# Gating the experts' linear input instead of their values, with one accumulator in layer 1

**Profile.** The page is one execution under the profiler, slowest core; times in us unless marked ns, Lnnn a source line. Parts: engine busy times, 40 slices in busy tenths (PEclk is TensorE's granted clock), DMA queues, the critical chain, the costliest instruction groups (busy, mean ns, idle before and its releaser), DMA issues.

```text
span 231.7 us, 3405 instructions; the slowest of 8 cores (212.5 to 231.7 us)
## 1 busy us (share of the span) xinstructions
PE 211.5 (91%) x1294; PEld 149.9 (65%) x1294; DVE 120.5 (52%) x283; ACT 69.5 (30%) x130; POOL 29.4 (13%) x39
## 2 busy tenths in 40 slices
PE   1899999946999699999999999999999997999992
PEld 1689788643654487887775566777766564656650
DVE  0220499699688346122267667311277548844454
ACT  2430330552224253111102144821132432344430
POOL 4300322331000120000000142000001206000110
PEclk9999999985599955755559999979999999999999
DMA  4999999700000000000000000000000000000000
GB/s 68 282 273 309 321 293 316 279 3 1 0 0 4 0 0 0 3 0 0 0 0 4 0 0 0 3 0 3 0 0 0 3 0 1 11 3 0 4 0 11
DMA packets 5647, 12.72 MB, mean 55 GB/s; under 512 B 1664, under 2 KB 2432, under 8 KB 5632
## 3 DMA queue, kind: packets, MB, share of 16 engines
q1 hardware_dynamic: 5632, 12.52, 18.1%
HBM read 12.38 MB, written 0.13 MB: 54 GB/s over the span
## 4 chain that ended last, share of the span: by engine, by line
PE 74%; DVE 16%; issue 3%; ACT 2%; POOL 2%; DMA 1%; SPq 0%; DVEq 0%; POOLq 0%
PE bank L610 27%; PE bank L642 13%; PE bank L667 9%; PE bank L535 5%; PE bank L669 4%; PE bank L593 4%; DVE prod L875 3%; DVE prod L851 3%; PE bank L512 2%; PE bank L498 2%; DVE scores L856 2%; POOL rstd L1086 2%; DMA centre_sb<-in_centre 1%; PE bank L503 1%; DVE hidden L981 1%
## 5 line engine op out<-in xcount | busy, mean ns | idle before, releaser
L610 PE MATMUL bank<-square_then_plain,weights 64*128 64x256 f32 x236 | 74.5, 450 | 0.9 <-DVE hidden L974 0.4
L611 PE MATMUL bank<-square_then_plain,weights 64*128 64x256 f32 x236 | 74.8, 451 | 0.0
L766 ACT ACTIVATE silu<-bank 128x512 f32<-128x512 f32 (+1 forms) x60 | 35.3, 590 | 98.5 <-PE bank L610 98.5
L974 DVE TENSOR_TENSOR hidden<-silu,bank 128x512 f32<-128x512 f32 (+1 forms) x60 | 39.9, 674 | 45.3 <-ACT silu L766 39.3
L610 PEld LDWEIGHTS bank<-square_then_plain,weights 64*128 64x128 f32 x236 | 46.2, 213 | 18.2 <-issue 9.8
L611 PEld LDWEIGHTS bank<-square_then_plain,weights 64*128 64x128 f32 x236 | 46.2, 213 | 0.0
L642 PE MATMUL bank<-hidden,weights 128*64 128x256 f32 x236 | 37.1, 410 | 1.8 <-DVE hidden L981 1.5
L667 PEld LDWEIGHTS bank<-lam_v_turned,toeplitz 128*128 128x128 f32 x128 | 22.4, 248 | 7.2 <-issue 6.9
L667 PE MATMUL bank<-lam_v_turned,toeplitz 128*128 128x16 f32 x128 | 24.9, 311 | 0.0
L642 PEld LDWEIGHTS bank<-hidden,weights 128*64 128x64 f32 x236 | 13.5, 139 | 14.5 <-issue 5.7
L981 DVE TENSOR_TENSOR hidden<-hidden,bank 128x512 f32<-128x512 f32 (+1 forms) x20 | 13.2, 660 | 17.4 <-PE bank L593 17.2
(11 more groups left out here) (124 smaller groups left out, 197.6 us busy)
## 6 DMA issues: line engine op xcount, KB each, us to landing
weights<-in_f_chunks SPq DMA_DIRECT2D x14, 384.0 KB, 16.9
toeplitz<-in_toep SPq DMA_DIRECT2D x4, 768.0 KB, 13.0
conv_weights<-in_conv SPq DMA_DIRECT2D x3, 576.0 KB, 10.0
prod<-in_sel SPq DMA_DIRECT2D x1, 456.0 KB, 6.1
conv_weights<-in_conv SPq DMA_DIRECT2D x1, 384.0 KB, 11.3
conv_weights<-in_conv SPq DMA_DIRECT2D x1, 288.0 KB, 4.8
weights<-in_f_chunks SPq DMA_DIRECT2D x1, 288.0 KB, 15.2
X<-in_x SPq DMA_DIRECT2D x1, 128.0 KB, 2.8
```

The costliest lines, as they stand in the source:

```text
L610: silu_side = pe.matmul(p1[i % 2][:, to], W[lower, s, UP:UP + PART], plain[lower, g], start=True, stop=True)
L611: linear_side = pe.matmul(p3[i % 2][:, to], W[upper, s, UP:UP + PART], plain[upper, g], start=True, stop=True)
L766: act.activation(S[:, i % 2, 0:n], p1[i % 2][:, 0:n], ACT.Silu).then_inc(silued, 1)
L974: dve.tensor_tensor(HB[:, i % HB_DEPTH, 0:n], S[:, i % 2, 0:n], p3[i % 2][:, 0:n], ALU.mult).then_inc(made, 1)
```

**Starting point.**

- time, median of 3: 233.19 us (233.19 to 233.54)
- profiled execution, its own time: 233.5 us
- span of the slowest core (core 5) in it: 231.7 us
- spans of cores 0 to 7: 230.8, 230.9, 231.0, 230.5, 226.9, 231.7, 212.5, 226.1 us
- mean granted clock of cores 0 to 7: 0.879, 0.881, 0.881, 0.879, 0.900, 0.882, 0.966, 0.899
- busy: PE, PEld (weight loads), DVE, ACT, POOL: 211.5, 149.9, 120.5, 69.5, 29.4 us
- chain that ended last: PE 74%, DVE 16%, issue 3%, ACT 2%, POOL 2%

**Task.**

```python
# layer 0: 16 experts of 128 hidden units; layer 1: 8 experts of 682
probs = softmax(tokens @ router)
gates = top-2 of probs, normalised to sum 1, zero elsewhere        # n x e
h1 = einsum('nc,ehc->neh', tokens, w1)
h3 = einsum('nc,ehc->neh', tokens, w3)
h = silu(h1) * h3                                                  # silu side * linear side
y = einsum('neh,ech->nec', h, w2)
out = einsum('ne,nec->nc', gates, y)
t = t + out
```

**Modification.** Pairs are told apart by `on_hidden`: the first 4 pairs of layer 0 and the pairs of the rests of layer 1 (now first in their layer, not last) are gated on their hidden values as before. For all others VectorE multiplies the token's input by the spread gates of two pairs' experts at once (`gate_input`: 128 x 512, each half of the partitions its own expert's gate), and the linear side of `up` takes that product as its input. The weights are laid out so that one expert's linear side lies in the lower and the other's in the upper partitions; both `up` results of a pair lie in one tile of two banks, silu sides in the inner blocks. In layer 1 all pairs accumulate in one bank; `weigh`, `keep_spread`, `add_y` and `sum_y` are gone. The selector grows from 912 to 1424 columns, is loaded for 32 rows only and later, and is copied by ScalarE later.

```diff
+ON_HIDDEN = (4, MIXED_PAIRS)
+GATINGS = ((("x", 0), ("h", 0), ("h", 1), ("x", 1), ("h", 2), ("h", 3)),
+           (("x", 0), ("h", 0), ("x", 1), ("h", 1)))
...
 def chunks_of(f, q):
+    if f == 0:
+        return [2 * q, 2 * q + 1]
+    if q < MIXED_PAIRS:
+        return [c for c in (E1 * FULL1 + 2 * q, E1 * FULL1 + 2 * q + 1) if c < CHUNKS1]
+    return [2 * (q - MIXED_PAIRS), 2 * (q - MIXED_PAIRS) + 1]
+
+def on_hidden(f, q):
+    return q < ON_HIDDEN[f]
...
-    add(A, ("select",), 0.9, const, (A, "square", 0, IMAGES - 1))
+    add(A, ("select",), 1.4, late, clear, (A, "keep_v", 0))
...
+        for q in range(ON_HIDDEN[f]):
+            hidden(q)
+        for kind, n in GATINGS[f]:
+            sp = then("spread", P, ("spread_gate", f, g, kind, n), 0.3, go, last.get("spread_used"))
+            if kind == "h":
+                u = add(V, ("gate", f, g, n), 0.33 * len(chunks_of(f, n)), mults[pair_index(f, g, n)], sp)
+            else:
+                u = add(V, ("gate_x", f, g, n), 0.66, c, sp)
+            gated[kind, n] = last["spread_used"] = u
+        for q in range(ON_HIDDEN[f]):
+            down(q)
+        for q in range(ON_HIDDEN[f], PAIRS[f]):
+            hidden(q)
+            down(q)
...
+    gated_x = sb("gated_x", [PART, 2, IMAGES, X_BLOCKS, 2, PIX])
+    pu = [ctx.enter_context(nc.psum_tensor(f"up{i}", [PART, 2, BANK], F32)) for i in range(2)]
+    up_blocks = lambda i: pu[i % 2][:, :, :].rearrange("p b (h n) -> p (b h) n", n=PIX)
+    silu_block, linear_block = (2, 1), (0, 3)
...
             def up(f, g, q):
+                if on_hidden(f, q):
+                    linear_in = plain[:, g]
+                else:
+                    pe.wait_ge(gate_applied, gating_index(f, g, "x", x_block(f, q)) + 1)
+                    linear_in = gated_x[:, f, g, x_block(f, q), expert_pair(f, q) % 2]
                 for b, c in enumerate(chunks):
-                    s, to = FIRST_SLOT[f] + c, slice(b * PIX, (b + 1) * PIX)
-                    silu_side = pe.matmul(p1[i % 2][:, to], W[lower, s, UP:UP + PART], plain[lower, g], start=True, stop=True)
-                    linear_side = pe.matmul(p3[i % 2][:, to], W[upper, s, UP:UP + PART], plain[upper, g], start=True, stop=True)
+                    s = FIRST_SLOT[f] + c
+                    for rows, block in ((lower, b), (upper, 2 + b)):
+                        source = linear_in if block == linear_block[b] else plain[:, g]
+                        last = pe.matmul(up_blocks(i)[:, block], W[rows, s, UP:UP + PART], source[rows], start=True, stop=True)
...
-            def weigh(g, p):
-                n = g * GROUPS1 + p
-                dve.tensor_tensor(pr if p else acc, py[:, 0:PIX], gs[:, :], ALU.mult).then_inc(weighed, 1)
...
+            def gate_input(f, g, n):
+                x, to = plain[:, g], gated_x[:, f, g, n]
+                dve.wait_ge(normed[2 * f + 1], g + 1)
+                dve.wait_ge(gate_spread, gating_index(f, g, "x", n) + 1)
+                dve.tensor_tensor(to, pg[:, :].rearrange("p (b n) -> p b n", n=PIX), x[:, None, :].to_broadcast(to.shape),
+                                  ALU.mult).then_inc(gate_applied, 1)
```

More of the change, by code:

```diff
@@ L52 @@
 GROUPS1 = E1 // 2
-FIRST_MIXED = GROUPS1 * FULL1
+MIXED_PAIRS = -(-MIXED // 2)
 EPS_GATE = (0.0, 1e-9)
 SEL_PAIRS = EMAX
-SEL_MIXED = SEL_PAIRS + GROUPS1 * PART
+SEL_MIXED = SEL_PAIRS + EMAX * CH
+ON_HIDDEN = (4, MIXED_PAIRS)
+GATINGS = ((("x", 0), ("h", 0), ("h", 1), ("x", 1), ("h", 2), ("h", 3)),
+           (("x", 0), ("h", 0), ("x", 1), ("h", 1)))
+X_BLOCKS = 2
 SEL_COLS = SEL_MIXED + MIXED * PART
@@ L92, in chunks_of, with expert_pair, x_block, gating_index @@
 def chunks_of(f, q):
[L93 to L110, removed]
+    if f == 0:
[3 more added lines that the diff above has]
+    return [2 * (q - MIXED_PAIRS), 2 * (q - MIXED_PAIRS) + 1]
+def expert_pair(f, q):
+    return q if f == 0 else (q - MIXED_PAIRS) // FULL1
+def on_hidden(f, q):
+    return q < ON_HIDDEN[f]
+def x_block(f, q):
+    return (expert_pair(f, q) - (ON_HIDDEN[0] if f == 0 else 0)) // 2
+def gating_index(f, g, kind, n):
+    return (IMAGES * len(GATINGS[0]) if f else 0) + g * len(GATINGS[f]) + GATINGS[f].index((kind, n))
 class Plan:
@@ L271, in experts, with hidden @@
         go = then("gate_out", A, ("turn_gates", f, g), 0.3, tg)
-        kept = None
-        for q in range(PAIRS[f]):
+        gated = {}
+        def hidden(q):
             i, n = pair_index(f, g, q), len(chunks_of(f, q))
@@ L276, in experts @@
             u = then("up", P, ("up", f, g, q), 0.45 * n, c, w, (A, "silu", *ups[i - 2][2:]) if i >= 2 else None,
-                     mults[i - 2] if i >= 2 else None)
+                     mults[i - 2] if i >= 2 else None, None if on_hidden(f, q) else gated["x", x_block(f, q)])
             ups.append(u)
@@ L281, in experts @@
             mults.append(m)
[L282 to L299, removed]
+        def down(q):
+            i = pair_index(f, g, q)
+            downs.append(then("down", P, ("down", f, g, q), 0.45, gated["h", q] if on_hidden(f, q) else mults[i],
+                              last.get("residual") if q == 0 else None))
@@ L300, in experts @@
+        for q in range(ON_HIDDEN[f], PAIRS[f]):
+            hidden(q)
+            down(q)
         if f == 1:
-            part = add(V, ("sum_y", g, 0), 0.4, last["added"])
-            part = add(V, ("sum_y", g, 1), 0.4, part, last["weighed"])
-            last["added"] = last["residual"] = add(V, ("fold", g), 1.15, part, d)
+            last["residual"] = add(V, ("fold", g), 1.15, downs[-1])
         else:
-            resid[2, g] = last["residual"] = add(V, ("residual", g), 0.4, d)
+            resid[2, g] = last["residual"] = add(V, ("residual", g), 0.4, downs[-1])
@@ L362, in two_layers @@
     sel = sb("sel_sb", [PART, SEL_COLS], F32R)
+    sel_raw = sb("sel_raw", [2 * EMAX, SEL_COLS])
     chan = sb("chan_sb", [PART, len(KINDS), GROUPS])
@@ L405, in two_layers @@
     gpair = sb("gate_pair", [PART, BLOCKS, 2 * EMAX])
-    gs = sb("gate_spread", [PART, PIX])
     qkv = sb("lam_qkv", [PART, IMAGES, PIX])
@@ L415, in two_layers @@
     other = centred_x
-    ps = [ctx.enter_context(nc.psum_tensor(f"bank{i}", [PART, BANK], F32)) for i in range(8)]
-    p1, p3, pg, py, M = ps[0:2], ps[2:4], ps[4], ps[5], ps[6:8]
+    pu = [ctx.enter_context(nc.psum_tensor(f"up{i}", [PART, 2, BANK], F32)) for i in range(2)]
+    ps = [ctx.enter_context(nc.psum_tensor(f"bank{i}", [PART, BANK], F32)) for i in range(4)]
+    p1, pg, py, M = [pu[0][:, 0], pu[1][:, 0]], ps[0], ps[1], ps[2:4]
+    up_blocks = lambda i: pu[i % 2][:, :, :].rearrange("p b (h n) -> p (b h) n", n=PIX)
+    silu_block, linear_block = (2, 1), (0, 3)
     pqk, pv = [p1[0], pg], [p1[1], py]
@@ L437, in two_layers @@
         "logits logits_added gate_diff gate_exped gate_pairs_made gates_turned gate_out")
-    up1, up3, silued, made, gate_spread, gated, gs_kept = sems("up1 up3 silued made gate_spread_done gated gs_kept")
-    down, weighed, y_added = sems("down weighed y_added")
+    up_done, silued, made, gate_spread, gate_applied = sems("up_done silued made gate_spread_done gate_applied")
+    down, y_taken = sems("down y_taken")
     lprojected, lkept, lturned, q_turned, kmaxed, kexped, lam, lprods, lsummed = sems(
@@ L446, in two_layers @@
     ready_x = lambda k: x_in if k == 0 else resid[k]
-    PARAM_DMAS, LATE_DMAS = 2, 9
+    PARAM_DMAS, LATE_DMAS = 1, 10
     def exps_until(f, g):
@@ L466, in _ @@
                 if tiles.start == 0:
-                    for to, name in ((chan[:, :, :], "chan"), (sel_raw, "sel")):
-                        sp.dma_start(to, d[name]).then_inc(params_in, 16)
+                    sp.dma_start(chan[:, :, :], d["chan"]).then_inc(params_in, 16)
             late = [(ff[:, :], "ff"), (projw[:, :, :], "proj"), (rank[:, :, :], "rank"), (head_mask[:, :], "head_mask"),
-                    (lam_w[:, :], "lam_w")]
+                    (lam_w[:, :], "lam_w"), (sel_raw[:, :], "sel")]
             late += [(t[f][:, :], f"f{f}_gate_{n}") for f in range(2) for t, n in ((gate_w, "w"), (gate_b, "b"))]
@@ L568, in turn_gates, with spread_gate @@
                 last.then_inc(gates_turned, 1)
[L570 to L573, removed]
+            def spread_gate(f, g, kind, n):
+                i = gating_index(f, g, kind, n)
                 if i == 0:
@@ L577, in spread_gate @@
                     pe.wait_ge(sel_ready, 1)
-                if f == 0:
-                    if i:
-                        pe.wait_ge(gated, i)
+                else:
+                    pe.wait_ge(gate_applied, i)
+                pe.wait_ge(gate_out, f * IMAGES + g + 1)
+                pair = lambda e: sel[:, SEL_PAIRS + e * PART:SEL_PAIRS + (e + 1) * PART]
+                if kind == "x":
+                    first = 2 * n + (ON_HIDDEN[0] if f == 0 else 0)
+                    which = [pair(first), pair(first + 1)]
+                elif f == 0:
```

(82 more changed lines are left out.)

13 lines of the change are left out of this document (1 added, 12 removed).

**Predicted.** TensorE, busy for 91% of the span, was taken to set the time through its work and clock. Savings summed to 5.2 us, giving 228 us; 0.5 us for the clock led to 227.5 us, range 211 to 232.5.

**After the run.** Change in run time: +7.1%.

| | before | after |
|---|---|---|
| time, median | 233.19 us (233.01 to 233.54) | 249.7 us (249.06 to 250.91) |
| ratio, with its 95% interval | | 1.071 (1.064 to 1.077) |
| profiled execution, its own time | 233.5 us | 249.26 us |
| span of the slowest core | 231.7 us | 247.5 us |
| mean granted clock, cores 0 to 7 | 0.879 to 0.966 | 0.797 to 0.858 |

The account below looks back on a forecast made before the run.

Parts of the forecast that it names:

- Eight spread products fewer, 2.2 us of TensorE: Layers 0 and 1: 38 products replace 46; four fewer double spreads give 1.7 us, merging single ones perhaps 0.5 us.
- 2 us at the end of image 0 of layer 0, as the last four pairs are no longer gated: End of image 0, layer 0: spreads no longer held up by the hidden products' gating on VectorE, about 2 us saved.
- 1 us at the end of the kernel: Kernel end: last pair not gated, the weighing and two additions to x (0.42 us each) go, about 1 us saved.
- The new order may keep some cores at full clock in the first stretch: Image 0's Toeplitz products, layer 0: some cores may stay at full clock, the slowest probably still falls; 0.5 us taken.
- The strongest way to the other side: Image 1's Toeplitz products: reordering drops the clock, costing some 10 us against 5 saved, 238 us; slower had chance 0.15.
- gating the input "beside TensorE": Both layers: gating the input adds four products of 128 x 512 per layer on VectorE, beside TensorE; no cost in the sum.

**Why the prediction was wrong.**

The forecast was 227.5 us, 2.4% faster; the kernel took 249.7 us, 7.1% slower. **The main cause: on every core of the changed kernel TensorE runs the second stretch of Toeplitz products (image 1's, among layer 1's experts) mostly at half clock, in 29.4 to 38.0 us where it took 22.7 to 24.3 us.** On the slowest core that is 13.7 of the 15.8 us by which its span grew, and another 2.3 us are lost behind the stretch until the clock is back.

The clock falls twice on seven of the eight cores. The first fall comes in an idle time ahead of the stretch, or up to 1.7 us behind it; the core that had this one alone took 29.4 us, and at full clock the same products take 22.1 us, so it costs some 7 us. The second comes inside the stretch, while TensorE is busy all the time at full clock, and brings the slowest cores to 38.0 us. Two things of the change act together there.

- *Pairs of chunks now wait for the gates.* An up product whose input is gated can't start before the gates are there; a hidden value or an output could be gated later. In layer 1 only two pairs (three chunks) are left to go ahead of the gates, for six before. The gates take a power operation of 2.89 us on GpSimd, image 1's normalisation stands behind it in GpSimd's queue, and TensorE is idle for 2.88 us, then runs a thin chain of small products. The granted clock was 1.00 before the idle time and 0.50 behind it. This dependency alone, put into the kernel before with its gating left as it was (the scheduler laid the tasks anew), made it 241.9 us for 233.4, with three of eight cores at 31.7 us for the stretch; there the clock fell about 7 us into it, behind no wait above 1 us.
- *The stretch is laid otherwise: products that spread a gate over the partitions lie between its first parts, where down products lay.* With this mixture TensorE is busy 10.00 of 10 us at 0.50. Starting the stretch behind the spreads brought it to 24.7 to 26.5 us on all cores and the kernel to 238.1 us, with the idle time still there; but this also put 90 products of 256 columns between the narrow ones for 75, so it doesn't show that the spreads are to blame. With two more pairs sent up ahead of the gates (longest idle time 1.10 us) and seven spread products in the stretch for five, seven of eight cores held full clock through most or all of it (21.0 to 22.7 us).

Neither accounts for the whole loss alone. With the idle time filled by products that change nothing the kernel took 240.6 us, with half of the cores at full clock (22.1 us for the stretch) and half not. With 3.6 us of idle time put into the kernel before it took 240.9 us; all cores had their clock back when the stretch began, and one lost it again inside. How the loss divides between the two isn't settled by this, nor is why one core falls and another with the same busy time doesn't, nor the 4.5 us by which the kernel with layer 1 alone changed (245.2 us) is faster than the whole change: moving a task also moves the order around it.

The granted clock is at 1.00 up to the idle time and at 0.50 behind it, and no other level stands in any of the traces. The Trainium skill (TensorE: Matmul & The Clock Gate, Part 1: The HAM clock gate) states that there are two states, that the low one is the default, and that activity releases the clock. The traces agree on the two states; that the low one is the default no run here shows. And while TensorE is busy for all of 23.9 us by the profile (from 160.4 us on the slowest core), with 16- and 32-column products between wider ones, the clock stays at 0.50.

The steps of the prediction, one by one:

- *Eight spread products fewer, 2.2 us of TensorE.* Right as a count (38 for 46). From the end of the first stretch to the end of the kernel a core of the kernel before took 111.9 us (5.1 of its first microseconds at 0.50, then full clock); with the idle time filled a core of the changed one took 112.5 us (3.8 us at 0.50), 2.6 of which (six products at 0.43 us) are the filling. So at most 2.0 us are gone there, and 1.4 if the difference in clock is taken off (an estimate); four of the eight products lie in that part, 0.9 us, and four ahead of it. The idle 2.88 us, which the prediction didn't have, are more than that: even with no change of clock this part would have come out at about 109.9 + 2.9 = 112.8 us, no faster.
- *2 us at the end of image 0 of layer 0, as the last four pairs are no longer gated.* The mechanism is right, the size about half: on core 4, at the same clock up to there (0.77 from 45 to 60 us, then 1.00), the next layer's first product starts at 70.94 us for 73.28. Of these 2.34 us 0.53 were there at the first spread (57.22 us for 57.75), and 0.86 belong to the item above (four of the spread products, two at a time, at 0.43 us), which leaves about 1 us for the waits.
- *1 us at the end of the kernel.* Wrong: from the end of the last product to the end of the span it was 3.8 us before and is 3.9 us now. The additions that went had been done while TensorE was still at its last products, and TensorE had waited for VectorE there for only 0.21 us.
- *The new order may keep some cores at full clock in the first stretch.* None did in the profiled execution: it took 34.0 to 36.6 us on all eight cores, where one had held it before. With the idle time filled, a change that acts only behind this stretch, two of eight cores ran it in 23.2 and 23.3 us, so the new order doesn't rule it out.
- *The strongest way to the other side: the second stretch falls too, 10 us lost, 238 us.* This is what happened. Slower was given 0.15, and the price was too low: 13.7 us in the stretch, 2.3 us behind it.

The step that failed is the one that put gating the input "beside TensorE", at no cost: the sum has no term for what the up products now wait for, and none for the clock of the second stretch. The runs showed 2.88 us of idle time on every core and a second stretch that took 13.7 us more. The prediction asked which products went and came. It didn't ask what a product now has to wait for, and what TensorE has to do in the meantime. The profile of the kernel before gave a warning: the second stretch was at 0.93 to 1.00 on all cores, though the same kind of stretch was at 0.50 to 0.55 on seven of eight cores earlier.

**What to carry to other kernels.**

Moving a factor from the output of a product to its input makes the product wait for the factor: count the work that can still go ahead of it, and compare it with the time the factor takes to come. A stretch of narrow products that holds full clock between others may be close to losing it; take the worth of an idle time or of a thinner mixture ahead of it from the cost of the whole stretch at half clock, not from the idle time itself. With eight cores the time is that of the one that falls: in one execution a single core of eight made 244.8 us out of a kernel whose other cores ended by 230.2 us.

**What the runs showed of the hardware.**

- The same program, at the same busy time (9.06 and 9.07 of 10 us) and full clock up to 140 us, then ran at 0.55 on one core and at 1.00 on another for the next 10 us. Which cores fall changes from one execution to the next.
- Two products of 256 columns, one on each half of the partitions, start 0.21 us after the pair before at full clock and 0.42 to 0.43 us at 0.50. All eight cores of the kernel before ran the 61.7 us behind the second stretch at a mean granted clock of 0.99 to 1.00. The Trainium skill (TensorE: Matmul & The Clock Gate, Part 1: The HAM clock gate) tells of a third level, 13/16, when three or more cores of a die run dense products. No trace here has it: every stretch of granted clock is at 0.50 or 1.00.
- A power operation of 128 x 16 took 2.89 us on GpSimd, one of 128 x 2 took 0.69 us.
